# A copy issued after the table stores, and the first 44 pairs of a weighted scatter kept back and scattered in one run

## The edit

The copy of x now waits until ScalarE has issued all the table stores. In the weighted scatter, the first 44 pairs get a buffer of their own for their sums and their row numbers, so that gathering, normalising and summing them doesn't wait for the scatters; GpSimd issues their 88 scatters in one run, ahead of the scatter of pair 44, once the copy has landed and the 44 sums are there. The order between pairs' scatters is kept. The beats that this touches are written out instead of looped (50 more at least), and a scratch buffer goes from six copies to two.

```diff
-def pipeline(eng, count, unroll, steps, rolled_to=None):
+def pipeline(eng, count, unroll, steps, rolled_to=None, static_to=0):
...
-    start = longest + unroll
+    start = longest + max(unroll, static_to)
...
+            sp.wait_ge(issued, 1)
             whole = lambda table: table[0:N, :].rearrange("(a b e) d -> a b (e d)", a=80, e=5)
             for i in range(0, N // 400, 25):
                     sp.dma_start(whole(x1)[:, i:i + 25, :], whole(x)[:, i:i + 25, :]).then_inc(k["x1_copied"], 16)
...
                     act.dma_start(to, frm, allow_slow_non_contiguous=True).then_inc(stored, 16)
                     n += 16
+            act.sem_inc(issued, 1)
             act.wait_ge(stored, n)
...
+    EARLY = 44
...
-        met = [ph.sb(f"met{q}", [P, 3 * P]) for q in range(U)]
+        met = [ph.sb(f"met{q}", [P, 3 * P]) for q in range(2)]
...
+        early_sums, early_at = ph.sb("early_sums", [P, EARLY, 2, D]), ph.sb("early_at", [P, EARLY, 2], I32)
+
+        def sums_of(t):
+            return early_sums[:, t.n, :, :] if t.static and t.n < EARLY else sums[t.slot][:]
+
+        def at_of(t):
+            return early_at[:, t.n, :] if t.static and t.n < EARLY else sidx[t.slot][:]
+
+        def slot_free(eng, t):
+            if not (t.static and t.n < EARLY + U):
+                eng.wait_ge(added, 32 * (t.n - U + 1))
...
             def drain(t):
                 act.wait_ge(s["acc_ready"], t.n + 1)
-                wait_count(act, added, 32 * (t.n - U + 1))
-                nc.scalar.copy(sums[t.slot][:], acc[t.slot % 2][:].rearrange("p (i d) -> p i d", i=2)
+                slot_free(act, t)
+                nc.scalar.copy(sums_of(t), acc[t.slot % 2][:].rearrange("p (i d) -> p i d", i=2)
                                ).then_inc(s["sums_ready"], 1)
 
-            pipeline(act, PAIRS, U, [(8, drain), (6, normalise), (5, deviation)])
+            pipeline(act, PAIRS, U, [(8, drain), (6, normalise), (5, deviation)], static_to=EARLY + U)
...
+            def scatter_early():
+                pool.wait_ge(k["x1_copied"], 16 * k["x1_copies"])
+                pool.wait_ge(s["sidx_ready"], EARLY)
+                pool.wait_ge(s["sums_ready"], EARLY)
+                for n in range(EARLY):
+                    wait_count(pool, added, 32 * n)
+                    for i in range(2):
+                        pool.indirect_dma_start(x1, bass.IndirectOffsetOnAxis(early_at[:, n, i:i + 1], 0),
+                                                early_sums[:, n, i, :], None, bounds_check=k["n"] + 2 * P - 1,
+                                                compute_op=ALU.add).then_inc(added, 16)
+
             def scatter(t):
-                if t.static and t.n == 0:
-                    pool.wait_ge(k["x1_copied"], 16 * k["x1_copies"])
+                if t.static and t.n < EARLY:
+                    return
+                if t.static and t.n == EARLY:
+                    scatter_early()
...
-            pipeline(pool, PAIRS, U, [(9, scatter), (1, gather)])
+            pipeline(pool, PAIRS, U, [(9, scatter), (1, gather)], static_to=EARLY + U)
```

More of the change, by code:

```diff
@@ L474, in edge_columns @@
         values_ready, turned, copied = ph.sem("values_ready"), ph.sem("turned"), ph.sem("copied")
-        stored = ph.sem("stored")
+        stored, issued = ph.sem("stored"), ph.sem("issued")
         loads = []
@@ L732, in histogram @@
                 ins.then_inc(s["counted"], 1)
-            pipeline(pe, PAIRS, U, [(1, row_of), (7, total), (3, histogram)])
+            pipeline(pe, PAIRS, U, [(1, row_of), (7, total), (3, histogram)], static_to=EARLY + U)
             pe.wait_ge(s["counts_ready"], 1)
@@ L787, in match @@
                 nc.vector.tensor_scalar(two[c][:], r[:, 0:2 * P], src(1), w(1), ALU.is_equal, ALU.mult)
-                nc.vector.scalar_tensor_tensor(out=met[c][:, 0:P], in0=r[:, 0:P], scalar=src(0),
+                nc.vector.scalar_tensor_tensor(out=met[c % 2][:, 0:P], in0=r[:, 0:P], scalar=src(0),
                                                in1=k["before"][:, P:2 * P], op0=ALU.is_equal, op1=ALU.mult,
                                                accum_out=before[c][:, 0:1])
-                nc.vector.scalar_tensor_tensor(out=met[c][:, P:3 * P], in0=r[:, 0:2 * P], scalar=src(1),
+                nc.vector.scalar_tensor_tensor(out=met[c % 2][:, P:3 * P], in0=r[:, 0:2 * P], scalar=src(1),
                                                in1=k["before"][:], op0=ALU.is_equal, op1=ALU.mult,
@@ L807, in index @@
                 dve.wait_ge(s["off_ready"], t.n + 1)
-                wait_count(dve, added, 32 * (t.n - U + 1))
-                nc.vector.tensor_tensor(sidx[c][:], off[c][:], cols[c][:, :, 0], ALU.add).then_inc(s["sidx_ready"], 1)
+                slot_free(dve, t)
+                nc.vector.tensor_tensor(at_of(t), off[c][:], cols[c][:, :, 0], ALU.add).then_inc(s["sidx_ready"], 1)
             def statistics(t):
@@ L839, in _ @@
             pipeline(dve, PAIRS, U, [(4, moments), (0, stage), (3, offset), (2, match), (2, hot), (4, index),
-                                     (5, inverse), (3, statistics), (5, shift)])
+                                     (5, inverse), (3, statistics), (5, shift)], static_to=EARLY + U)
             dve.wait_ge(s["counted"], PAIRS)
```

## The program it belongs to

```python
h = jnp.maximum(_layernorm(x, axis=-1), 0.0)
x = x + _L0_gnn_ref(h, edge_weight, src, dst)   # values, row, col = edge_weight, src, dst
h = jnp.maximum(_layernorm(x, axis=-1), 0.0)
x = x + _L1_gnn_ref(h, edge_index, ...)          # two GATv2 convolutions

def _L0_gnn_ref(x, values, row, col):
    msgs = values[:, None] * x[col]
    return jax.ops.segment_sum(msgs, row, num_segments=50000)
```

## Where the time went without the edit

| what | us |
|---|---|
| kernel before, median of 3 runs (7245.33 to 7252.33) | 7248.19 |
| the profiled execution's own time | 7232.3 |
| span of the profile | 7230.6 |
| SyncE issues the copy of x, from | 39.56 |
| ScalarE issues the table stores, from / last one issued by | 52.12 / 203.79 |
| SyncE waits at the end of the column stage, in one wait | 175.5 |
| first gather / first scatter issued by GpSimd | 222.81 / 244.53 |
| last scatter issued by GpSimd | 1548.11 |

### Profiler output for the unedited kernel

One profiled execution on the slowest core, in us unless ns is written; L12 is line 12 of the kernel. 1 busy time (PEld: TensorE's weight loads), 2 busy tenths in 40 slices (PEclk: granted clock), 3 DMA queues, 4 the chain that ended last, 5 costly groups with the idle time before them and its releaser, 6 DMA issues. The chain is left out here.

```text
span 7230.6 us, 118610 instructions
## 1 busy us (share of the span) xinstructions
PE 4435.3 (61%) x22840; PEld 3423.4 (47%) x22840; DVE 5044.1 (70%) x20374; ACT 3733.6 (52%) x10127; POOL 4495.0 (62%) x4199
## 2 busy tenths in 40 slices
PE   0455555559999996655556699999974444440000
PEld 0233333349999996111111599999972222220000
DVE  1566666658888887777777699999974444446666
ACT  0222222236666665777777699999972222222222
POOL 0687888844443445777777455555547777757776
PEclk9856666679999998676677799999985555555555
DMA  8544444446665566888888565555545555547777
GB/s 250 116 79 78 79 79 79 79 94 209 205 210 200 201 210 204 281 296 290 291 295 275 180 214 205 200 195 193 190 138 151 162 156 158 162 127 265 260 246 237
DMA packets 616102, 1363.06 MB, mean 189 GB/s; under 512 B 83324, under 2 KB 243085, under 8 KB 614968
## 3 DMA queue, kind: packets, MB, share of 16 engines
q1 hardware_dynamic: 377912, 808.02, 33.2%
q0 software_dynamic: 226672, 500.64, 27.3%
q10 hardware_dynamic: 11248, 51.91, 1.8%
HBM read 861.28 MB, written 622.49 MB: 205 GB/s over the span
## 5 line engine op out<-in xcount | busy, mean ns | idle before, releaser
L1830 PE MATMUL np_op<-np_w_part,np_hTa 128*128 128x258 f32 x6256 | 1045.1, 289 | 1.2 <-DVE np_hTb L1731 1.1
L1253 POOL DMA_INDIRECT ed_gr<-xr,ed_idx x784 | 843.2, 1076 | 239.1 <-issue 210.5
L1126 POOL TENSOR_TENSOR np_g<-np_lr 128x516 f32<-128x516 f32 x391 | 508.4, 1300 | 771.8 <-DVE np_own L1064 643.5
L1249 POOL DMA_INDIRECT ed_gl<-xl,ed_idx x784 | 846.5, 1080 | 226.7 <-issue 185.4
L1409 PE MATMUL ed_acc<-ed_v,ed_same 128*128 128x512 f32 x784 | 638.5, 910 | 444.7 <-ACT ed_out L1289 420.2
L1264 ACT ACTIVATE ed_ab<-ed_g 128x512 f32<-128x512 f32 (+1 forms) x784 | 409.2, 522 | 891.9 <-DVE ed_g L1309 891.7
L1830 PEld LDWEIGHTS np_op<-np_w_part,np_hTa 128*128 128x128 f32 x6256 | 859.4, 190 | 2.4 <-DVE np_hTb L1731 1.5
L1309 DVE TENSOR_TENSOR ed_g<-ed_gl,ed_gr 128x516 f32<-128x516 f32 (+1 forms) x784 | 435.7, 556 | 595.5 <-issue 435.8
L1409 PE MATMUL ed_acc<-ed_gl,ed_same 128*128 128x256 f32 x784 | 459.4, 690 | 538.8 <-ACT ed_out L1289 391.9
L1152 PE MATMUL np_lp<-np_w_part,np_hTa 128*128 128x344 f32 x3128 | 782.5, 333 | 0.2
L896 POOL DMA_INDIRECT x<-l_sums,l_sidx x392 | 627.4, 1601 | 161.3 <-issue 121.8
(11 more groups left out here) (255 smaller groups left out, 13129.5 us busy)
## 6 DMA issues: line engine op xcount, KB each, us to landing
oute<-ed_out SPq DMA_DIRECT2D x49, 2080.0 KB
xl<-np_lr SPq DMA_DIRECT2D x65, 1548.0 KB
xr<-np_lr SPq DMA_DIRECT2D x65, 1548.0 KB
np_l<-xl SPq DMA_DIRECT2D x65, 1536.0 KB
oute<-ed_out SPq DMA_DIRECT2D x49, 1032.0 KB
xl<-np_lr SPq DMA_DIRECT2D x65, 771.0 KB
xr<-np_lr SPq DMA_DIRECT2D x65, 771.0 KB
x<-in_x_dram SPq DMA_DIRECT2D x5, 10000.0 KB, 103.4
```

The source lines that it names most:

```text
L1126: nc.gpsimd.tensor_tensor(g[t.slot % 3][:], lr[S.q][:, j, 0:F + H], lr[S.q][:, j, F + H:2 * (F + H)], ALU.add).then_inc(s["g_ready"], 1)
L1249: pool.indirect_dma_start(gl[t.slot][:], None, xl, bass.IndirectOffsetOnAxis(idx[S.q][:, S.j, 0:1], 0), bounds_check=k["n"] - 1).then_inc( ...
L1253: pool.indirect_dma_start(gr[t.slot % 8][:], None, xr, bass.IndirectOffsetOnAxis(idx[S.q][:, S.j, 1:2], 0), bounds_check=k["n"] - 1).then_ ...
L1830: ins = nc.tensor.matmul(op[q][:, i, 0:G + 2], h[:, c * P:(c + 1) * P], w_parts[part][:, c, i, :], start=(n == 0), stop=(n == 3 * KC - 1))
```

## Forecast, written ahead of the run

The prediction took the serial chain of accumulating scatters, 6.68 us a pair, to bound the kernel. The first scatter 110 us later, less 4 us saved by the run, gave 7354 us, range 7275 to 7415.

## On the chip

Slower: a run takes 2.6% more time than it did.

The change made the kernel slower: 7435.31 us (median of 4 runs, 7431.66 to 7440.63) against 7249.59 us for the kernel before (4 runs), a ratio of 1.0258 with a 95% interval of 1.0244 to 1.0273, about 186 us more.

What follows compares the result with a forecast made beforehand.

Steps and rivals of the forecast that it cites:

- the chain of scatters sets the end: Weighted scatter: each pair's two scatters wait for the last pair's landing, 6.68 us a pair; end moves with first scatter.
- the run gains almost nothing on it: Run of 44 early pairs: gathers are already hidden in the landing time, so it saves about 4 us.
- the copy lands near 233 us at best: Copy of x: starts near 63 us instead of 39.6, transfers about 170 us, plus whatever the gathers take.
- VectorE's pace, 4.2 us a pair: Weighted scatter: VectorE's busy time per pair; the 28 pairs left after 250 us at 4.2 us end near 365 us.
- What a gather costs beneath the copy: Gathers during the copy: 3 packets an engine at 1.4 us, about 4.5 us each, 9 us a pair, some 18 pairs by 250 us.
- nothing changes behind the scatter stage: Stages after the weighted scatter: the forecast gave them no term, only the first scatter's delay less the run's saving.
- its own sum gave 120: First scatter: run of 44 starts at about 365 us, 120 later than before; the forecast then took 110.

## Looking back

### Why the prediction was wrong

**The main cause of the outcome.** The kernel became 186 us slower, and 150 us of that are one wait: GpSimd may not scatter anything before the sums of 44 pairs are there and, in its own order, the gathers of 52 pairs are issued. The first scatter moved from 244.5 to 399.9 us, while each pair of scatters still takes about 6.6 us, because each waits for the landing of the one before. Cutting the run from 44 pairs to 12 (and, by the same constant, the beats written out beyond those of before from 42 to 48 down to 12) brought the first scatter from 399.9 back to 272.6 us and the kernel from 1.026 to 1.009 of its time before; moving the copy alone, without any run, put the first scatter at 237.6 us and the kernel at 0.998.

**That the chain of scatters sets the end, and that the run gains almost nothing on it: right.** The forecast took 4 us for it; it was 5 us (first scatter 155.3 us later, last scatter 150.05 us later). That the two are so close is in part luck: the run itself took 6.48 us a pair against 6.69 for the same pairs before, which saves 9 us, and 4 us of that were lost again among the pairs behind it. Gathers had been hidden in the landing time of the scatters before, so taking them out of the way freed an engine that nobody waited for.

**That the copy lands near 233 us at best: right in size.** Its last piece was issued at 67.65 us and landed 172.4 us later, at 240 us.

**That VectorE's pace, 4.2 us a pair, limits the gathers once they flow: right.** It was 3.9 us.

**What a gather costs beneath the copy: the step that failed, mis-sized by half.** The forecast had the mechanism, an alternation of small packets with the copy's large ones, but took 1.4 us for such a turn: 1792 packets of table stores, 112 for each of 16 engines, in 160 us. From that came 9 us for a pair of gathers, and 18 pairs by about the copy's landing. But only 714 of these packets ran in the 140 us (63 to 203 us) in which the copy filled the queues, which makes 140 x 16 / 714 = 3.1 us a turn; 1041 ran from 204 to 217 us, while the copy ran out. The copy's packet of 28 KB was a mean of the same kind, with the small table loads in it. From 63 to 203 us a packet is 58 KB. After the change a turn took 2.96 us, and 3 turns for each gather make 6 x 2.96 = 17.8 us a pair; 12 pairs had been issued when the copy landed. The other 40 needed 40 x 3.93 = 157 us, so the first scatter came 155 us later and not 120. With the same copy, issued inside the scatter stage, the size of its pieces alone moved the first scatter from 402.8 us (large) to 276.3 us (5 KB) and the kernel from 7450.2 to 7317.7 us, which shows that these turns, and no lack of bandwidth, held the gathers back.

**That nothing changes behind the scatter stage: the step that was missing.** The sum ended with the last scatter, but of the 186 us some 36 lie behind it (186 less the 150 of the scatter stage; the two single profiles put 56 us there). In the profiles the first projection stage took 1323.9 us instead of 1280.5 us, although none of its code was touched, and the first edge softmax 10 us more. The projection stage took 1319 to 1329 us in every kernel tried that has the run of early pairs, 1282.6 us with the copy alone moved, and 1226.5 us with only the written-out beats. So neither the moved copy nor the long code as such explains the loss; what does, is open.

The predicted 7354 us was thus 81 us short. About 44 us of that are in the scatter stage (forecast 106 more, measured 150): 35 us from the mis-sized turn, and 10 us because the forecast took 110 us where its own sum gave 120, less 1 us that the run saved beyond its 4. The rest lies behind that stage.

### What to carry to other kernels

Before giving work a head start, ask what the serial chain behind it waits for: a chain of dependent scatters gains from its first link starting sooner, not from having many links ready, and a batch that must be complete before the first link goes delays all of them. When small transfers are to run beneath a large copy, look at the packets of the two queues in a stretch where both run: if they count one for one, the small ones are paid in packets of the large one, and smaller pieces, issued where their longer issue holds up nobody, give the turns back. Take the size of such a packet, and the time of a turn, from a stretch in which the copy runs throughout, not from a mean that also holds what came before or after it.

### What the runs showed of the hardware

The first projection stage, whose source is the same in all kernels, took 1280.5 us before, 1323.9 us after the change, and 1226.5 us in a kernel that differs from before only in that 42 to 48 more beats of the scatter stage are written out for each engine. In its loop VectorE stands, before and after, at each of 18 turns, and the view of waits puts that down to no other engine ("issue"). The waits of before, and then of after, over that stage (engine, line, what it waited for: us in total, times, longest):

```profile
DVE np_hTb L1047 <- issue: 81.3, 20, 4.9
```

```profile
DVE np_hTb L1075 <- issue: 106.9, 36, 6.5
```

With the beats alone written out, no such wait is left. The DMA queue of instructions over the same stage, in the kernel before:

```profile
q14 instruction: 103, 0.84, 0.2%
```

and in the one with the beats alone written out:

```profile
q14 instruction: 15, 0.12, 0.0%
```

There, in three windows of 100 us each in the middle of the stage, of which this is one, TensorE is never idle, at the full granted clock:

```profile
1850.00:1950.00 100.00, 100.00 (x657) 99.36 (x656) 88.10 (x412) 66.85 (x137) 42.84 (x33) 1.00 0.63 206
```

In after, with a stop at each turn, TensorE is idle for 4 to 7% of five such windows, and the clock, a mean of its levels of 1.2 and 2.4 GHz, lies between 0.93 and 0.98; one of them:

```profile
1950.00:2050.00 100.00, 92.76 (x572) 91.41 (x571) 77.58 (x359) 59.09 (x120) 36.38 (x29) 0.93 0.59 192
```

From the first operation of one tile to that of the next across a turn of the loop VectorE took 8.6 us in the kernel before and 9.9 us in after, against 2.9 and 3.0 us within the loop; with the beats alone written out, no gap stands out. One reading of these lines is that the loop's code is loaded again at each turn, or not, by where it lies, with 54 us of 1280 us hanging on it here; no run moved that stage's code and left all else as it was, so this is argued and not shown. The Trainium skill, "Runtime: NRT & Kernel Launch", section "Instruction fetch mechanics", says that a taken branch to code outside the two pages at hand has to wait until the page it goes to is fetched. The 103 and 15 packets of the instruction queue agree with that. Why the turns of after cost 1.3 us more than those of before, with nearly the same number of instruction packets (104), the runs don't tell.

The other thing not expected is that a copy in pieces of 5 KB kept SyncE issuing for 148 us, of the 173 us that the copy took, where large pieces were issued in 4 us. Where the end of a stage waited for SyncE, the next stage began at 213 instead of 73 us; issued within the scatter stage, the same pieces held up no stage's start.
